# Projections of the last graph set, and their store, moved ahead of the first attention queries and of the fetch of set 2

## The chip, the cores and the metric

The kernel runs on all 8 cores of one Trainium2 chip. Each core works on 16 of the 128 graphs and no data passes between cores. The time of a run is the device time of the slowest core in microseconds; three runs of the kernel before gave 264.59, 264.76 and 267.27, median 264.76.

## The reference

`x` is 128 graphs of 128 nodes with 128 features, `adj` a 0/1 matrix for each graph. Four residual layers follow one another, each on the rectified layer norm of `x`:

```python
h = relu(layernorm(x)); x = x + L0(h, adj)   # gated graph network, 3 GRU steps
h = relu(layernorm(x)); x = x + L1(h, adj)   # additive attention, softmax over rows
h = relu(layernorm(x)); x = x + L2(h, adj)   # additive attention, softmax over columns
h = relu(layernorm(x)); x = x + L3(h, adj)   # transformer block
# L3:
allowed = (adj > 0) | (adj^T > 0) | eye
q, k, v = split(h @ Wqkv.T + bqkv)           # 8 heads of 16
scores = where(allowed, (q / 4) k^T, -inf); ctx = softmax(scores) v
y = layernorm(h + ctx @ Wo.T + bo)
out = layernorm(y + relu(y @ W1.T + b1) @ W2.T + b2)
```

The change lies in L3, where the projections end and the attention begins.

## The kernel before

**Tiling.** A core's 16 graphs are 4 sets (0 to 3) of 4 graphs. A set is 128 partitions by 512 columns. There is no scheduler: `write_engines` (line 1630) writes out the order of each engine's instructions by hand, and semaphores tie the engines together. An engine that waits holds all that stands behind it in its own list.

**Projections of a set** (`project`, line 929). TensorE makes queries (line 1015), keys (line 1019), values (line 1025) and the mask of allowed pairs (lines 1001 to 1005). ScalarE writes the float16 high part of queries and keys (line 1049) and a copy of it (line 1055), takes the values (line 1060), and turns the mask into `barred` (line 1040). VectorE (`lows`, line 1073) writes the low part, what float16 lost. The three parts lie in a staging buffer, of which there are three (`RING`), so set 3 uses the buffer of set 0 again.

**Through DRAM.** The attention needs the parts in another layout. On the sync engine's queue (SP), `store(p)` (line 955) writes the queries and the keys of set p to DRAM, 384 KB each; `fetch(p)` (line 964) waits for that store to land (line 961) and reads it back in four DMAs of 192 KB.

**Attention** (`attend`, line 1090). A unit is one graph and four of the eight heads: 8 units for a set, 32 in all. It is done twice. First by query: `by_query(n)` puts barred and scores into bank A or B (lines 1126, 1132), and VectorE takes the row maxima (line 1234). When a set's 8 maxima are there, TensorE turns them (line 1158), VectorE makes the shift from them (lines 1243, 1245), and SP writes the shift into the query tile with four DMAs of 4 KB (`give_shift`, line 1116). Then by key: `by_key` waits for all four of these DMAs to land, 

```python
            if u == 0:
                pe.wait_ge(shift_in[m], 64)
```

computes the scores again with the shift in them into banks C, D, E, and ScalarE takes the exponentials; `weigh` multiplies with the values, `turn_back` turns the result. The queries run 13 units ahead (`START`, `AHEAD`): query units 0 to 12 are done before the loop over the units starts, unit 8 being the first of set 1, which waits for the fetch of set 1. Query unit 13 stands just before the first by-key unit.

**The order around the change.** On TensorE, the projections of set 3 are spread through query units 7 to 12; on VectorE the lows of set 3 follow maximum 8; on SP the store of set 3 follows the fetches of sets 1 and 2 and the shift of set 0.

After the attention comes the feed-forward part, one set after another, on all engines.

Of the kernel before, what the change touches and what calls it, by code (L numbers as in the profile page):

```python
# [1578 lines left out]
def program(nc, io, out):  # L1579
    sems = []  # L1580
    with ExitStack() as kept:
# [34 lines left out]
        with ExitStack() as late:  # L1616
# [4 lines left out]
            with ExitStack() as middle:  # L1621
                proj = project(nc, maker(middle, "proj"), w, norm, links, hT, hT_ready, wt, att, scr, q, k, v, h,
                               barred, banks)
            ffn = feed_forward(nc, maker(late, "ffn"), out, w, x_sb, ctx, h, proj, attn, banks)
        write_engines(nc, w, x_sb, adj, wt, gru, att, proj, attn, ffn)
    nc.clear_and_free_semaphores(sems)
    nc.all_engine_barrier()


def write_engines(nc, w, x_sb, adj, wt, gru, att, proj, attn, ffn):  # L1630

    UNITS = attn.UNITS
    ALL_UNITS = SETS * UNITS

    FIRST, START, AHEAD = 9, 13, 13
    HEAD = ALL_UNITS - AHEAD + 1

    def queries_by(n):

        return min(START + 2 * n, AHEAD + n, ALL_UNITS + 1)  # L1640

    with nc.Block() as block:
        @block.sync
        def _(sp):
            gru.load(sp)
            wt.fill_others(sp)
            moves, shifts, results = proj.sync(sp), attn.sync(sp), ffn.sync(sp)
            moves.store(0)
            moves.fetch(0)
            moves.store(1)  # L1650
            moves.store(2)
            moves.fetch(1)
            moves.fetch(2)
            shifts.give_shift(0)
            moves.store(3)
            moves.fetch(3)
            for m in range(1, SETS):
                shifts.give_shift(m)
            for e in range(len(ffn.ENDS)):
                results.store(e)  # L1660
            results.finish()

        @block.gpsimd
        def _(pool):
            wt.constants(pool)
            wt.fill_first(pool)
            g, a, p, f = gru.gpsimd(pool), att.gpsimd(pool), proj.gpsimd(pool), ffn.gpsimd(pool)
            g.run(a.mask)
            for slot in range(2 * SETS):
                a.slot(slot)  # L1670
            p.begin()
            for slot in range(2 * SETS, 2 * SETS + STREAMS + 1):
                a.slot(slot)
            for slot in range(SETS):
                p.residual(slot)
            f.begin()
            f.first_root(0)
            f.first_norm(0)
            f.first_root(1)
            for slot in range(SETS):  # L1680
                f.slot(slot)
            for e in range(SETS - 1, len(ffn.ENDS)):
                f.second_norm(e)

        @block.tensor
        def _(pe):
            g, a, p, t, f = gru.tensor(pe), att.tensor(pe), proj.tensor(pe), attn.tensor(pe, proj), ffn.tensor(pe)
            g.run()
            pe.wait_ge(wt.scores_ready, 1)
            a.score(0)  # L1690
            a.make_wh(0)
            g.to_nodes(SETS - 1)
            g.to_features(SETS + 1)
            for slot in range(1, 2 * SETS):
                a.slot(slot, a.turn_h if slot < 2 * SETS - 1 else lambda _: p.turn_h(0))
            for slot in range(SETS - 1):
                p.queries(slot)
                p.keys(slot)
                if slot == 0:
                    a.stay_awake(2 * SETS - 1)  # L1700
                p.turn_h(slot + 1)
                if slot == 0:
                    a.weigh(2 * SETS - 1)
                p.values(slot)
                p.mask(slot)

            t.queries(0, 8)
            p.queries(SETS - 1)
            t.queries(8, 9)
            p.keys(SETS - 1)  # L1710
            t.queries(9, 10)
            p.values(SETS - 1)
            t.queries(10, 12)
            p.mask(SETS - 1)
            t.queries(12, START)
            for n in range(ALL_UNITS + 1):
                t.queries(queries_by(n), queries_by(n + 1))
                t.unit(n)
                if n == HEAD:
                    f.turn_ctx(0)  # L1720
                if n == HEAD + 2:
                    f.project_ctx(0)
                if n == HEAD + 3:
                    f.turn_ctx(1)
                if n == HEAD + 5:
                    f.project_ctx(1)
                if n == HEAD + 8:
                    f.turn_y(0)
            for slot in range(SETS):
                f.slot(slot, meanwhile=(lambda: t.unit(ALL_UNITS + 2)) if slot == 0 else None)  # L1730

        @block.scalar
        def _(act):
            wt.load(act)
            g, a, p, t, f = gru.scalar(act), att.scalar(act), proj.scalar(act), attn.scalar(act), ffn.scalar(act)
            g.run(take_next=lambda: a.take_h(0))
            a.load_exp()
            for slot in range(2 * SETS):
                a.slot(slot, a.take_h if slot < 2 * SETS - 1 else lambda _: p.take_h(0))
            a.slot(2 * SETS, None)  # L1740
            for slot in range(SETS):
                p.slot(slot, meanwhile=(lambda: a.slot(2 * SETS + 1, None)) if slot == 0 else None)
            for n in range(ALL_UNITS):
                t.unit(n)
                if n == HEAD:
                    f.take_ctx(0)
                if n == HEAD + 3:
                    f.take_ctx(1)
                if n == HEAD + 8:
                    f.take_y(0)  # L1750
            for slot in range(SETS):
                f.slot(slot)

        @block.vector
        def _(dve):
            g, a, t, f = gru.vector(dve), att.vector(dve), attn.vector(dve, proj), ffn.vector(dve)
            p = proj.vector(dve)
            g.run()
            a.slot(0)
            g.result(SETS - 2)  # L1760
            g.result(SETS - 1)
            for slot in range(1, 2 * SETS):
                a.slot(slot)
            a.slot(2 * SETS)
            for slot in range(STREAMS):
                a.slot(2 * SETS + slot + 1, lows=lambda: p.lows(slot))
            for slot in range(STREAMS, SETS - 1):
                p.lows(slot)
            t.query_maxima(0, FIRST)
            p.lows(SETS - 1)  # L1770
            t.query_maxima(FIRST, START)
            t.clear()
            head = {3: lambda: f.first_sum(0), 4: lambda: f.first_statistics(0), 5: lambda: f.first_moments(0),
                    7: lambda: f.norm_y(0), 8: lambda: f.first_sum(1), 9: lambda: f.first_statistics(1),
                    10: lambda: f.halve_y(0), 11: lambda: f.first_moments(1)}
            for n in range(ALL_UNITS + 3):
                t.query_maxima(queries_by(n), queries_by(n + 1))
                t.unit(n)
                if n - HEAD in head:
                    head[n - HEAD]()  # L1780
            for slot in range(SETS):
                f.slot(slot)
            f.last_ends()
# [51 lines left out]
```

## Time and profile before

| | |
|---|---|
| runs of the kernel before | 264.59, 264.76, 267.27 us |
| the profiled execution, its own time | 263.2 us |
| its span (slowest core, 5) | 261.4 us |
| spans of the eight cores | 255.6 to 261.4 us |
| busy on core 5 | PE 216.5, DVE 204.2, ACT 135.0, POOL 87.8 us |
| DMA queue 1 (SP's and ACT's hardware DMAs) | 14.75 MB, 20.1% of 16 engines' span |
| chain that ended last | PE 31%, DVE 30%, DMA 12%, issue 11%, ACT 9% |

A span runs from a core's first to its last instruction; the profiled execution's own time is 1.8 us longer than its span. PE is TensorE, DVE VectorE, ACT ScalarE, POOL GpSimd, SP SyncE. Averages over the span say little here, since the stages have different limits; the stretch around the change goes from about 144 us (store of set 0) to about 177 us. The granted clock tells the level of TensorE's clock: 1.00 is 2.4 GHz, 0.50 is 1.2 GHz.

### The profile page before, as it was taken

The numbers are of one execution on the slowest core, as the hardware profiler recorded it, in microseconds if no ns is written. First come the engines' busy times: TensorE is split into PE (matmuls) and PEld (weight loads), VectorE is DVE, ScalarE is ACT, GpSimd is POOL, SyncE is SP. The second block draws the span as 40 slices with busy tenths as digits, with TensorE's granted clock in tenths as the row PEclk, the third lists the DMA queues.
The fourth block names the chain that finished last, engine by engine and source line by source line (L and its number), as shares of the span: only waits on it lengthen the run. The fifth ranks groups of instructions, "written<-read, shape, count | busy, mean of one in ns | idle before, by whom it ended". The sixth has DMA issues, their size and how long they took to land.

```text
span 261.4 us, 4690 instructions; the slowest of 8 cores (255.6 to 261.4 us)
## 1 busy us (share of the span) xinstructions
PE 216.5 (83%) x1652; PEld 135.9 (52%) x1652; DVE 204.2 (78%) x599; ACT 135.0 (52%) x292; POOL 87.8 (34%) x89
## 2 busy tenths in 40 slices
PE   5489898889998867778789966699999999977780
PEld 1144544445443555657676543366666666773670
DVE  0577999998989795687999956387776487999983
ACT  1026655566565673888879951253435555422230
POOL 8110434332275841113111397000000053472641
PEclk9658999999999998999999999799999999997996
DMA  5989910000000000000000498863000000000111
GB/s 124 281 175 418 393 48 0 3 0 1 3 1 0 0 3 0 0 3 3 1 0 3 142 240 208 139 186 60 3 3 3 4 3 3 0 3 38 43 41 41
DMA packets 8216, 17.09 MB, mean 65 GB/s; under 512 B 1280, under 2 KB 4608, under 8 KB 8064
## 3 DMA queue, kind: packets, MB, share of 16 engines
q1 hardware_dynamic: 7760, 14.75, 20.1%
q10 hardware_dynamic: 432, 2.04, 2.9%
q8 instruction: 13, 0.21, 0.4%
q14 instruction: 11, 0.09, 0.1%
HBM read 7.28 MB, written 4.19 MB: 44 GB/s over the span
## 4 chain that ended last, share of the span: by engine, by line
PE 31%; DVE 30%; DMA 12%; issue 11%; ACT 9%; SPq 2%; POOL 2%; DVEq 1%; POOLq 0%; ACTq 0%
DMA adj<-in_adj 6%; DMA k_scratch<-proj_k 4%; DVE ffn_xo L1542 4%; DVE norm_z L153 3%; ACT att_probs L733 3%; DVE gru_rn L504 3%; DVE gru_state L534 3%; DVE gru_split L462 2%; PE bankH L1192 2%; DVE gru_kept L529 2%; PE bankF L1182 2%; DMA k<-k_scratch 2%; PE bankG L1182 2%; SPq L964 2%; DVE gru_split L460 1%
## 5 line engine op out<-in xcount | busy, mean ns | idle before, releaser
L142 POOL TENSOR_TENSOR norm_rstd<-norm_vareps,minus_half 128x4 f32<-128x4 f32 x16 | 16.3, 1018 | 52.6 <-DVE norm_vareps L128 52.6
L142 POOL TENSOR_TENSOR ffn_norm_rstd<-ffn_norm_vareps,minus_half 128x4 f32<-128x4 f32 x4 | 4.1, 1032 | 53.5 <-DVE ffn_norm_vareps L128 53.5
L118 DVE BATCH_NORM_STATS2 norm_stats<-x_sb 128x6 f32<-128x128 f32 x64 | 13.9, 280 | 9.4 <-DMA x_sb<-in_x 9.1
L551 POOL TENSOR_TENSOR gru_zh<-gru_z,gru_state 128x512 f32<-128x512 f32 x8 | 10.2, 1270 | 21.3 <-ACT gru_z L433 21.3
L1234 DVE TENSOR_REDUCE attn_top<-bankA 128x4 f32<-128x512 f32 x16 | 11.0, 685 | 8.0 <-PE bankA L1132 7.6
L1234 DVE TENSOR_REDUCE attn_top<-bankB 128x4 f32<-128x512 f32 x16 | 11.0, 686 | 5.0 <-PE bankB L1132 4.9
L153 DVE TENSOR_SCALAR norm_z<-x_sb,norm_mv,norm_rstd 128x128 f32<-128x128 f32 x48 | 14.2, 359 | 0.8 <-POOL norm_rstd L142 0.7
L551 POOL TENSOR_TENSOR gru_zh<-gru_z,gru_first 128x512 f32<-128x512 f32 x4 | 5.1, 1268 | 22.9 <-ACT gru_z L433 22.9
L1542 DVE SCALAR_TENSOR_TENSOR ffn_xo<-ffn_centred,ffn_rstd,ffn_lifted 128x128 f32<-128x128 f32 x16 | 11.6, 776 | 1.2 <-DVE ffn_centred L1529 1.2
L1126 PE MATMUL bankA<-barred,minus_ident 128*128 128x512 bf16 x16 | 6.3, 396 | 5.9 <-DMA k<-k_scratch 5.1
L440 ACT ACTIVATE gru_n<-gru_arg,b_in 128x512 f32<-128x512 f32 x12 | 8.7, 722 | 3.1 <-DVE gru_arg L508 3.0
L1212 ACT ACTIVATE attn_probs<-bankE 128x512 f32<-128x512 f32 x10 | 6.0, 597 | 8.3 <-PE bankE L1132 8.3
L1459 ACT ACTIVATE ffn_hidden<-bankC,pack 128x512 f32<-128x512 f32 x4 | 2.7, 687 | 14.3 <-PE bankC L1410 14.3
L1212 ACT ACTIVATE attn_probs<-bankD 128x512 f32<-128x512 f32 x11 | 6.6, 597 | 6.9 <-PE bankD L1132 6.9
L1212 ACT ACTIVATE attn_probs<-bankC 128x512 f32<-128x512 f32 x11 | 6.6, 597 | 6.3 <-PE bankC L1132 6.3
L1435 PE MATMUL bankG<-pack,ffn_hidden 128*128 128x128 f32 x80 | 9.8, 275 | 0.0
L1435 PEld LDWEIGHTS bankG<-pack,ffn_hidden 128*128 128x128 f32 x80 | 9.6, 192 | 0.2
L430 ACT ACTIVATE gru_r<-bankD,b_rz 128x512 f32<-128x512 f32 x6 | 4.1, 688 | 10.6 <-PE bankD L344 10.6
L529 DVE TENSOR_TENSOR gru_kept<-gru_keep,gru_n 128x512 f32<-128x512 f32 x12 | 8.2, 687 | 1.5 <-ACT gru_n L440 1.2
L1353 POOL TENSOR_TENSOR ffn_rstd<-ffn_vareps,minus_half 128x4 f32<-128x4 f32 (+1 forms) x5 | 4.5, 907 | 14.1 <-DVE ffn_vareps L1523 14.1
L430 ACT ACTIVATE gru_r<-bankC,b_rz 128x512 f32<-128x512 f32 x6 | 4.1, 688 | 9.2 <-PE bankC L344 9.2
L534 DVE TENSOR_TENSOR gru_state<-gru_kept,gru_zh 128x512 f32<-128x512 f32 x12 | 8.3, 692 | 0.1
(336 smaller groups left out, 699.2 us busy)
## 6 DMA issues: line engine op xcount, KB each, us to landing
q<-q SPq DMA_DIRECT2D x7, 512.0 KB, 17.7
k<-k SPq DMA_DIRECT2D x3, 512.0 KB, 16.3
q_scratch<-proj_q SPq DMA_DIRECT2D x4, 384.0 KB, 4.0
k_scratch<-proj_k SPq DMA_DIRECT2D x4, 384.0 KB, 4.4
q<-q_scratch SPq DMA_DIRECT2D x8, 192.0 KB, 4.6
k<-k_scratch SPq DMA_DIRECT2D x8, 192.0 KB, 4.7
pack<-in_pack ACTq DMA_DIRECT2D x1, 1030.5 KB, 12.0
x_sb<-in_x SPq DMA_DIRECT2D x4, 256.0 KB, 14.1
```

Source lines behind the costliest of these rows:

```text
L118: nc.vector.bn_stats(norm.stats[i % 2][:, g, :], x[:, graph(g)])
L142: nc.gpsimd.tensor_tensor(norm.rstd[s][:], norm.vareps[s][:], w["minus_half"][:], ALU.pow).then_inc(norm.rstd_ready, 1)
L153: inst = nc.vector.tensor_scalar(z[:, graph(g)], x[:, graph(g)], norm.mv[s][:, g, 0:1], norm.rstd[s][:, g:g + 1], ALU.subtract, ALU.mult)
L440: nc.scalar.activation(n[s][:], arg[s][:], ACT.Tanh, bias=w["b_in"][:], scale=1 / GATE_SCALE).then_inc(n_ready, 1)
L529: nc.vector.tensor_tensor(kept[s][:], keep[s][:], n[s][:], ALU.mult).then_inc(kept_done, 1)
L534: nc.vector.tensor_tensor(state[s][:], kept[s][:], zh[s][:], ALU.add).then_inc(state_ready, 1)
L551: nc.gpsimd.tensor_tensor(zh[s][:], z[s][:], h_of(k, s)[:], ALU.mult).then_inc(zh_ready, 1)
L1182: inst = nc.tensor.matmul(o_b[go % 2][32 * j:32 * j + HD + 1, par * P:(par + 1) * P], v[:, go, 2 * j + par, :], probs[n % RING][:, graph(j ...
L1212: nc.scalar.activation(probs[n % RING][:], s2_b[n % RING][:], ACT.Exp).then_inc(probs_ready, 1)
L1234: nc.vector.reduce_max(out, s1_b[u % 2][:].rearrange("p (a n) -> p a n", a=PAIRS), AX.X).then_inc(top_ready, 1)
L1435: inst = nc.tensor.matmul(out_bank(f, g)[:, graph(g)], hidden[s][:, b, graph(g)], w["Wff2_T"][:, b, :], start=first and b == 0 and g == gr ...
L1542: inst = nc.vector.scalar_tensor_tensor(out=xo[s][:, graph(g)], in0=centred2[s][:, graph(g)], scalar=rstd2[s][:, g:g + 1], in1=lifted[s][: ...
```

## The change

On SP the store of set 3 goes ahead of the fetch of set 2. On TensorE the projections of set 3 go ahead of query unit 0, but for the values, which follow unit 1, and the mask, which follows unit 3. On VectorE the lows of set 3 go ahead of maximum 0. No instruction is added or dropped.

```diff
-    FIRST, START, AHEAD = 9, 13, 13
+    START, AHEAD = 13, 13
...
             moves.store(1)
             moves.store(2)
             moves.fetch(1)
+            moves.store(3)
             moves.fetch(2)
             shifts.give_shift(0)
-            moves.store(3)
             moves.fetch(3)
...
-            t.queries(0, 8)
             p.queries(SETS - 1)
-            t.queries(8, 9)
             p.keys(SETS - 1)
-            t.queries(9, 10)
+            t.queries(0, 2)
             p.values(SETS - 1)
-            t.queries(10, 12)
+            t.queries(2, 4)
             p.mask(SETS - 1)
-            t.queries(12, START)
+            t.queries(4, START)
...
-            t.query_maxima(0, FIRST)
             p.lows(SETS - 1)
-            t.query_maxima(FIRST, START)
+            t.query_maxima(0, START)
```

SP's queue from the last fetch of set 1 to the fetch of set 3; `proj_q160` and `proj_k160` are the staging buffers that set 3 uses, `q20` the query tile of set 2, `q00` and `q01` those of set 0:

```order
 L964 DMA k1<-k_scratch 48x1x2048
+L955 DMA q_scratch<-proj_q160 128x3x512
+L955 DMA k_scratch<-proj_k160 128x3x512
 L964 DMA q20<-q_scratch 48x1x2048
 L964 DMA k2<-k_scratch 48x1x2048
...
 L1116 DMA q00<-attn_shift0 1x16x128 x2
 L1116 DMA q01<-attn_shift0 1x16x128 x2
-L955 DMA q_scratch<-proj_q160 128x3x512
-L955 DMA k_scratch<-proj_k160 128x3x512
 L964 DMA q30<-q_scratch 48x1x2048
```

The two stores of set 3 passed the four fetches of set 2 and the four shift DMAs of set 0, which now stand behind them.

VectorE from the lows of set 2 to the shift of set 0 (`attn_top0` holds the maxima of set 0):

```order
 L1073 SCALAR_TENSOR_TENSOR proj_k162<-bankC,pack,proj_k162 128x512
+L1073 SCALAR_TENSOR_TENSOR proj_q160<-bankF,pack,proj_q160 128x512
+L1073 SCALAR_TENSOR_TENSOR proj_k160<-bankD,pack,proj_k160 128x512
 L1234 TENSOR_REDUCE attn_top0<-bankA 128x4
 L1234 TENSOR_REDUCE attn_top0<-bankB 128x4
...
 L1245 SCALAR_TENSOR_TENSOR attn_shift0<-bankB,attn_shift0 32x128
 L1234 TENSOR_REDUCE attn_top1<-bankA 128x4
-L1073 SCALAR_TENSOR_TENSOR proj_q160<-bankF,pack,proj_q160 128x512
-L1073 SCALAR_TENSOR_TENSOR proj_k160<-bankD,pack,proj_k160 128x512
 L1234 TENSOR_REDUCE attn_top1<-bankB 128x4
```

The two lows of set 3 passed nine maxima and the two instructions of the shift of set 0.

TensorE behind the mask of set 2, the rows that the change puts there (`hT1` is the rectified norm of set 3, `k0`, `q00` and `q01` are keys and queries of set 0):

```order
 L1005 MATMUL bankH<-identb,links 128x128 x4
+L1015 MATMUL bankF<-hT1,pack 128x512
+L1019 MATMUL bankD<-hT1,pack 128x512
 L1126 MATMUL bankA<-barred,minus_ident 128x512
 L1132 MATMUL bankA<-k0,q00 128x128 x4
 L1126 MATMUL bankB<-barred,minus_ident 128x512
 L1132 MATMUL bankB<-k0,q01 128x128 x4
+L1025 MATMUL bankG<-pack,hT1 128x128 x4
```

Queries and keys of set 3 passed query units 0 to 8, so that no projection stands any longer between the first query unit of set 1 and the first by-key unit.

## Rows read from the trace of the kernel before

**Rows 1.** Spans and mean granted clock of the cores.
```profile
core 5: 261.4 us, clock 0.947
```
**Rows 2.** Timeline of TensorE, core 5: start us, us, instruction, idle before and releaser.
```profile
155.05 0.39 PE L1126 MATMUL bankA<-barred,minus_ident 128*128 128x512 bf16 x1 [1.08 <-DMA k<-k_scratch]
...
160.30 1.08 PE L1015 MATMUL bankF<-hT,pack 128*128 128x512 f32 x2
161.25 0.28 PE L1158 MATMUL bankB<-ident,attn_top 128*32 128x128 f32 x1
165.59 0.61 PE L1126 MATMUL bankA<-barred,minus_ident 128*128 128x512 bf16 x1 [4.05 <-DMA k<-k_scratch]
...
166.41 2.02 PE L1019 MATMUL bankD<-hT,pack 128*128 128x512 f32 x2
...
172.65 0.38 PE L1126 MATMUL bankC<-barred,minus_ident 128*128 128x512 bf16 x1
```
**Rows 3.** Chain of waits, core 5: start us, us, what.
```profile
151.46 6.85 DMA k_scratch<-proj_k
```
**Rows 4.** Busy time in stretches, core 5: width, the engines' busy us, clock, DMA share, GB/s.
```profile
164.00:166.00 2.00, 0.41 (x2) 0.14 (x3) 0.00 (x0) 0.00 (x0) 0.00 (x0) 0.81 1.05 178
166.00:168.00 2.00, 2.00 (x7) 1.01 (x6) 1.34 (x2) 0.00 (x0) 0.00 (x0) 0.50 1.02 172
168.00:170.00 2.00, 2.00 (x15) 1.41 (x14) 0.76 (x3) 1.47 (x3) 0.00 (x0) 0.84 0.42 53
170.00:200.00 30.00, 29.76 (x379) 18.53 (x377) 23.16 (x55) 12.78 (x22) 0.00 (x0) 1.00 0.22 55
```
**Rows 5.** Timeline of SP, core 5: start us, us of the issue, which DMA.
```profile
150.17 0.58 SPq L964 DMA_DIRECT2D k<-k_scratch  x1
...
154.17 0.42 SPq L955 DMA_DIRECT2D k_scratch<-proj_k  x1
158.33 0.55 SPq L964 DMA_DIRECT2D q<-q_scratch  x1
...
162.64 0.58 SPq L964 DMA_DIRECT2D k<-k_scratch  x1
163.26 2.43 SPq L1116 DMA_DIRECT2D q<-attn_shift  x4
169.81 0.37 SPq L955 DMA_DIRECT2D q_scratch<-proj_q  x1
170.33 0.38 SPq L955 DMA_DIRECT2D k_scratch<-proj_k  x1
```
**Rows 6.** Issues from 150.17, 154.17, 162.64, 163.26, 165.1, 170.33 us: KB, us to landing.
```profile
k<-k_scratch SPq DMA_DIRECT2D x1, 192.0 KB, 4.8
...
k_scratch<-proj_k SPq DMA_DIRECT2D x1, 384.0 KB, 5.8
...
k<-k_scratch SPq DMA_DIRECT2D x1, 192.0 KB, 7.3
...
q<-attn_shift SPq DMA_DIRECT2D x1, 4.0 KB, 6.7
...
q<-attn_shift SPq DMA_DIRECT2D x1, 4.0 KB, 6.1
...
k_scratch<-proj_k SPq DMA_DIRECT2D x1, 384.0 KB, 3.0
```
**Rows 7.** Timeline of ScalarE and VectorE, core 5, where the projections end.
```profile
154.47 0.69 ACT L1040 ACTIVATE barred<-bankH,bar_bias 128x512 bf16<-128x512 f32 x1
...
155.70 0.69 DVE L1234 TENSOR_REDUCE attn_top<-bankA 128x4 f32<-128x512 f32 x1 [2.74 <-PE bankA L1132]
...
160.51 0.69 DVE L1234 TENSOR_REDUCE attn_top<-bankB 128x4 f32<-128x512 f32 x1
...
161.89 0.28 DVE L1245 SCALAR_TENSOR_TENSOR attn_shift<-bankB,attn_shift 32x128 f16<-32x128 f32 x1
166.66 0.69 DVE L1234 TENSOR_REDUCE attn_top<-bankA 128x4 f32<-128x512 f32 x1 [4.49 <-PE bankA L1132]
```
**Rows 8.** Core 0: timeline of TensorE, and busy time in stretches.
```profile
159.55 0.39 PE L1126 MATMUL bankA<-barred,minus_ident 128*128 128x512 bf16 x1 [2.34 <-DMA k<-k_scratch]
...
160.00:162.00 2.00, 2.00 (x6) 0.63 (x4) 1.35 (x2) 0.00 (x1) 0.00 (x0) 0.53 1.03 178
```

## The prediction

> **What bounds the kernel now.** I read the cores first: core 5 is the slowest, with a span of 261.4 us [rows 1], so all that follows is read on it. Then the chain of waits and TensorE's timeline around the change. TensorE idles 4.05 us until query unit 8 starts at 165.59, released by the fetch of set 1 [rows 2]. The reader is to see there that this wait is the DMA queue's: the fetch could be issued only at 158.33 [rows 5], when the store of set 1, issued at 151.46, had taken 6.85 us to land [rows 3]. From 165.59 to 172.65, the first by-key unit, TensorE does query units 8 to 13 and what is left of the projections of set 3. From there the stretch is TensorE's own: it is busy 29.76 of 30 us from 170 to 200 at granted clock 1.00 [rows 4]. So a shift of the first by-key unit is a shift of the end, and the question is at what time after the change that unit can start.
>
> Two things release it: TensorE coming to it, and the four shift DMAs of set 0 having landed. The second is the view that decides. These DMAs are issued from 163.26 on, directly behind the fetches of set 2 [rows 5], 4 KB each, and yet take 6.7 us (the first) and 6.1 us (the last, issued near 165.1) to land [rows 6]: at 169.96 and about 171.2. The last fetch of set 2 lands at 162.64 + 7.3 = 169.94 [rows 5, 6]. The shifts thus wait behind set 2 in a saturated queue (DMA share 1.05 and 1.02 up to 168 us [rows 4]). Before the change they are 172.65 - 171.2 = 1.4 us early. That is all the room there is.
>
> **Part 1, the projections on TensorE.** Removed between unit 8 and the by-key unit: the keys at half clock, 2.02 us for their two instructions [rows 2], with the ScalarE and VectorE steps that maximum 9 waited for, and values and mask. Afterwards units 8 to 13 only alternate with VectorE's maxima, at some 0.7 us each (the eight maxima of set 0 start between 155.70 and 160.51, seven steps of 0.69 us [rows 7]). Maximum 8 starts at 166.66 [rows 7], so maximum 11 ends about 166.66 + 4 x 0.69 = 169.4 and unit 13 about 170.2. At half clock a query unit costs at most 0.9 us (0.61 us for its first instruction, then four), six of them 5.4 us, so 171.0 at the latest. Taken alone this part makes TensorE ready 172.65 - 170.2 = 2.4 us earlier.
>
> What it adds ahead of unit 0: queries and keys, 0.95 us each (160.30 to 161.25 [rows 2]), 1.9 in sum, of which 1.08 us fall into the present wait for the fetch of set 0 [rows 2], so unit 0 starts some 0.6 us late. On VectorE the lows of set 3 go first; ScalarE is busy with the mask of set 2 until 155.1 [rows 7], makes the two high parts in some 1.3 us, and maximum 0 starts near 157.1 in place of 155.70. Values and mask lie largely beside VectorE's maxima; I give the mask 0.3 us. The shift of set 0, ready at 162.2 [rows 7], is then ready at about 163.8. The cover of these 1.6 us is the wait for the fetch of set 1, which does not move (its issue at 158.33 hangs on the store of set 1 alone), and SP, which reaches the shifts only later (next part). Cost: nothing. The DMA queue covers it by several us, and if the cover were gone it would cost up to 1.6 us.
>
> **Part 2, the store on the DMA queue.** After fetch 1 has been issued (end 160.78 or so) the two stores of set 3 are issued; their inputs are there at about 157.4. They hold SP 2 x 0.52 us (169.81 to 170.33 [rows 5]), so the fetches of set 2 go out from 161.85, the shifts from 164.3 to 166.8. These issue times are hidden, since the queue is still full. What is not hidden is the work of the two stores, 768 KB, which now lies ahead of set 2 and of the shifts. Its price: the last fetch of set 0 lands at 150.17 + 4.8 = 154.97, and the stores of sets 1 and 2, back to back behind it, have landed at 154.17 + 5.8 = 159.97 [rows 5, 6]: 5.0 us for two, 2.5 us each. Lower bound: store 1 landed at 151.46 + 6.85 = 158.31, so 1.66 us for the second of the pair. Upper bound: store 3 alone, in an empty queue, takes from 169.81 to 170.33 + 3.0 = 173.33, 3.5 us with its latency. I take 2.5, since the queue is as full here as there. The shifts land at 171.2 + 2.5 = 173.7, and the by-key unit starts there: **+1.1 us** against 172.65 (bounds +0.2 and +2.1).
>
> As to a page price: by the Trainium skill, "DMA: Bandwidth & Descriptors", section "Where 436 GB/s comes from", the ceiling is 435 GB/s, which would be 1.8 us for a store as an estimate, and the sum +0.4 us; no row here shows a store at that speed.
>
> The 2.4 us of part 1 are thus not received: TensorE arrives at 170.2 and waits 3.5 us for the shifts. Fetch 2 lands near 172.4 and is needed three units after the by-key start, some 4 us later; fetch 3, whose store has long landed, goes out directly behind the shifts. Neither is late.
>
> **Part 3, the clock.** On core 5 an idle time of 4.05 us was followed by clock 0.50, on core 0 already one of 2.34 us, with 0.53 in the stretch behind it [rows 2, 4, 8]. The new idle time, 3.5 us, lies between the two, and follows a stretch in which TensorE is busy only about two thirds. What a low stretch costs dense work is the granted share that is missing: on core 5, 2 x (0.19 + 0.50 + 0.16) = 1.7 us (from 0.81, 0.50 and 0.84 [rows 4]). Before the change it fell mainly on work ahead of the by-key unit. Afterwards it falls in part on units 0 to 2, where TensorE is the bound. Bounds 0 and 1.7; I take 1.0, as the low level may begin before the wait has ended. **+1.0 us.**
>
> **Sum**: +1.1 + 1.0 = +2.1 us. The profiled execution goes from 263.2 to 265.3. The median of the runs shown, 264.76, lies 1.56 above it, so I forecast 264.76 + 2.1 = **266.9 us**. The rest of the kernel has the same work in the same order and moves along.
>
> **Rivals.**
>
> *The shifts do not wait behind the store.* Then TensorE's readiness decides: by-key at 170.2, no long idle time, -2.4 us, 262.4 us. It speaks for it that the DMAs are small. Against it, first shift and last fetch of set 2 land within 0.02 us of each other [rows 5, 6] though the shift is a fiftieth of the size. It decides if the shifts land before 172.65. By the Trainium skill, the page "DMA: Bandwidth & Descriptors", section "Queues, rings and completion order", an engine takes descriptors in ring order, but a later one may finish before an earlier one, and completion on one issuing queue is not first in, first out; by that rule the shifts could overtake and the time be 262.4. The trace does not show such overtaking. Chance 0.07.
>
> *The queue's delay just fills the room.* Store 3 costs 1.66 us or little more, and the clock holds or falls in the wait: between 0 and +0.8, about 265.1 us. For it: the second store of a pair did land 1.66 us after the first. Against: reads and writes in turn kept the queue as slow as it was. Chance 0.22.
>
> *The full clock loss on top of a full store.* Store 2.8 to 3.5 us, or the low level starting just as the shifts land: +1.4 + 1.7 = +3.1 us, up to +3.8: 267.9 to 268.6 us. With eight cores and the slowest counting, this is not remote. Chance 0.30.
>
> The forecast itself, between +0.8 and +2.7, has 0.41.
>
> **Numbers.** Range 264.0 to 268.9: the bounds of the sum are +0.2 and +3.8 (265.0 and 268.6), widened below for partial overtaking, above for the scatter of the runs. Left out is the -2.4 case and the tails. About 1%, 2.65 us, is what can be told from no change. Faster by more than that would need more than the 2.4 us of part 1: 0.04. Slower by more is the third rival and a little of the forecast: 0.31. Within: 0.65.
>
> **What the new profile would show.** Right if the by-key unit in bank C has an idle time of 2 to 4 us before it, released by a shift DMA, with shifts that took 7 us or more to land, the last near 173.7; if query units 8 to 13 take some 4.6 us; if the granted clock is low near 172 to 176. Wrong if the by-key unit follows unit 13 without a wait (then I am too slow by up to 4.5 us), if the fetch of set 1 lands at another time, or if the clock stays at 1.00 (then +1.1 remains).

## The result and the profile after

The changed kernel takes 267.8 us in the median of 12 runs (266.15 to 269.29), the kernel before 264.67 in its own 12 (263.58 to 267.27). The ratio is 1.0099, 95% interval 1.007 to 1.0127: slower by 2.6 us by that ratio, and by 3.1 us between the medians. Forecast were 266.9 us and +2.1. The ratios here and below leave out the runs in which one die ran at a lower clock, so they are not the quotients of the medians beside them.

The profiled execution of the change took 269.29 us, with a span of 267.5 us on core 3. Its whole span against 261.4 [rows 1] would mislead: on core 3 of the change the store of set 0 is issued at 145.92, where the median core of before issues it at 141.8, and all up to there is the same code. So I measure each core from that store, and take the median of the eight cores. This table is worked out from the timelines of TensorE and SP of all cores; the turns are the matmuls of line 1158.

| us after the store of set 0, median core | before | after |
|---|---|---|
| query unit 0 starts | 10.7 | 11.5 |
| turn of the maxima of set 0 | 16.9 | 18.6 |
| query unit 8 starts (fetch of set 1 has landed) | 20.6 | 21.0 |
| first by-key unit starts | 27.5 | 29.2 |
| turn of set 1 | 30.8 | 34.5 |
| turn of set 3 | 54.3 | 58.1 |
| from the turn of set 3 to the end of the span | 62.3 | 62.3 |

The loss lies wholly between query unit 0 and the turn of set 1, +3.7 us: +1.6 up to the first by-key unit, and the three units behind it take 5.0 us in place of 3.2. What follows takes as long as before. The table of one execution says +3.8 and the ratio from 12 runs says +2.6; the table shows where the time goes, the runs how much it is.

The chain of waits of the changed kernel, core 3, in order of time (start us, us, what):

```profile
154.04 6.23 DMA k_scratch<-proj_k
...
162.79 0.51 SPq L955
...
163.41 0.43 SPq L955
...
169.06 7.86 DMA q<-attn_shift
176.92 0.05 issue
176.97 0.61 PE bankC L1126
177.58 0.43 PE bankC L1132 x4
```

The last shift DMA is a link of the chain now, which it was not before. The two issues of line 955 ahead of it are the store of set 3. TensorE's timeline on the same core, to be read beside [rows 2]:

```profile
157.80 0.39 PE L1126 MATMUL bankA<-barred,minus_ident 128*128 128x512 bf16 x1 [0.60 <-DMA k<-k_scratch]
...
164.55 0.28 PE L1158 MATMUL bankB<-ident,attn_top 128*32 128x128 f32 x1 [0.79 <-DVE attn_top L1234]
168.49 0.61 PE L1126 MATMUL bankA<-barred,minus_ident 128*128 128x512 bf16 x1 [3.66 <-DMA k<-k_scratch]
...
172.99 0.61 PE L1126 MATMUL bankB<-barred,minus_ident 128*128 128x512 bf16 x1
176.97 0.61 PE L1126 MATMUL bankC<-barred,minus_ident 128*128 128x512 bf16 x1 [3.13 <-DMA q<-attn_shift]
```

Before, the by-key unit in bank C had no idle time in front of it. Now it waits 3.13 us for a shift, and on the eight cores 2.4 to 5.3 us. The shifts' own rows (issued from 167.21, the last at 169.06), as in [rows 6]:

```profile
q<-attn_shift SPq DMA_DIRECT2D x1, 4.0 KB, 7.8
...
q<-attn_shift SPq DMA_DIRECT2D x2, 4.0 KB, 7.7
```

The first of these four DMAs takes 7.8 us here, against 6.7 in [rows 6]. Over the eight cores the first takes 5.1 to 7.8 us and the last 5.2 to 7.9.

And the clock in stretches of 2 us on core 3, as in [rows 4]:

```profile
174.00:176.00 2.00, 0.00 (x0) 0.00 (x0) 1.04 (x3) 0.00 (x0) 0.00 (x0) 1.00 1.07 186
176.00:178.00 2.00, 1.03 (x6) 0.71 (x7) 0.00 (x0) 0.00 (x0) 0.00 (x0) 0.73 0.88 154
178.00:180.00 2.00, 2.00 (x19) 1.10 (x16) 0.69 (x1) 0.85 (x2) 0.00 (x0) 0.50 0.05 8
180.00:182.00 2.00, 2.00 (x29) 1.04 (x22) 0.98 (x2) 0.95 (x2) 0.00 (x0) 0.92 0.00 0
```

After an idle stretch at granted clock 1.00 (174 to 176 us) the clock falls to 0.50 just as the dense by-key work starts; the first matmul there takes 0.61 us in place of 0.38 [rows 2].

### The profile page after: what moved, and what is told of

Its sections match the earlier page's. It is cut to its first block, busy times and chain, and to the rows that moved or that the text cites. A ratio compares the mean times of both kernels' runs of the same rounds, so it can differ in the third digit from the quotient of the medians.

```text
span 267.5 us, 4690 instructions; the slowest of 8 cores (259.1 to 267.5 us)
## 1 busy us (share of the span) xinstructions
PE 218.1 (82%) x1652; PEld 136.9 (51%) x1652; DVE 204.7 (77%) x599; ACT 135.0 (50%) x292; POOL 88.1 (33%) x89
## 3 DMA queue, kind: packets, MB, share of 16 engines
q1 hardware_dynamic: 7760, 14.75, 20.2%
q10 hardware_dynamic: 432, 2.04, 2.9%
## 4 chain that ended last, share of the span: by engine, by line
DVE 32%; PE 29%; DMA 13%; issue 11%; ACT 9%; SPq 3%; POOL 2%; DVEq 1%; POOLq 0%
DMA adj<-in_adj 7%; DVE ffn_xo L1542 4%; DVE norm_z L153 3%; DMA q<-attn_shift 3%; ACT att_probs L733 3%; DVE gru_rn L504 3%; DVE gru_state L534 3%; DVE gru_split L462 2%; DMA k_scratch<-proj_k 2%; PE bankH L1192 2%; PE bankF L1182 2%; DVE gru_kept L529 2%; SPq L964 2%; PE bankG L1182 2%; DVE h L153 2%
## 5 line engine op out<-in xcount | busy, mean ns | idle before, releaser
L142 POOL TENSOR_TENSOR norm_rstd<-norm_vareps,minus_half 128x4 f32<-128x4 f32 x16 | 16.3, 1018 | 51.6 <-DVE norm_vareps L128 51.6
L551 POOL TENSOR_TENSOR gru_zh<-gru_z,gru_state 128x512 f32<-128x512 f32 x8 | 10.2, 1271 | 21.3 <-ACT gru_z L433 21.3
L1126 PE MATMUL bankA<-barred,minus_ident 128*128 128x512 bf16 x16 | 7.0, 439 | 4.6 <-DMA k<-k_scratch 4.3
```

What stands on the lines that cost most here:

```text
L142: nc.gpsimd.tensor_tensor(norm.rstd[s][:], norm.vareps[s][:], w["minus_half"][:], ALU.pow).then_inc(norm.rstd_ready, 1)
L551: nc.gpsimd.tensor_tensor(zh[s][:], z[s][:], h_of(k, s)[:], ALU.mult).then_inc(zh_ready, 1)
```

## The experiments

The theory: the change has two halves that pull apart. The order on TensorE and VectorE makes TensorE ready early; the order on SP puts 768 KB of transfer ahead of the shifts, TensorE idles for them, and the idle time costs clock on top. The rivals: the reordered projections themselves cost; the position in the queue is nothing to so small a DMA; the low clock has another source.

**The engines' half alone.** Against the changed kernel:

```diff
             moves.fetch(1)
-            moves.store(3)
             moves.fetch(2)
             shifts.give_shift(0)
+            moves.store(3)
             moves.fetch(3)
```

> The change on TensorE and VectorE alone; on SP the store of set 3 stays behind the shift of set 0, as before. Theory (the shifts wait behind the store in the DMA queue): the shifts land as early as before, about 26.7 us after the issue of the store of set 0, TensorE is ready before that, and the first by-key unit starts some 1 us earlier than before in place of 1.6 us later; a low clock may eat up to 1.7 us of it. Time between 263.2 and 265.5 us, at any rate 2 us or more under the full change's 267.8. Rival (the reordered projections on TensorE and VectorE are what costs): 267 us or more, as the full change.

Measured: 263.9 us, ratio to before 0.9977 (0.9936 to 1.0018). The interval holds no change, so the same kernel ran again:

> The change on TensorE and VectorE alone once more, on a chip shared with the run above, to narrow its interval (0.9936 to 1.0018). By the stage table it starts the first by-key unit 1.2 us earlier than before: ratio 0.993 to 0.997. Rival (nothing of it reaches the end): 0.998 to 1.002.

Measured: 263.43 us, ratio 0.9929 (0.9896 to 0.9963). In the two profiles the first by-key unit starts 26.3 and 26.9 us after the store of set 0 (27.5 before), the three units behind it take 3.16 us, and the turn of set 3 comes at 53.0 and 53.6. The rival falls: neither run comes near the 267 us of the full change, and the second shows this half to be faster than before, which the first alone could not. TensorE now waits for the shifts for 0 to 2.1 us over the cores of both profiles; core 2 of the first of the two, TensorE's timeline:

```profile
162.47 0.39 PE L1126 MATMUL bankA<-barred,minus_ident 128*128 128x512 bf16 x1 [1.33 <-DMA k<-k_scratch]
...
167.85 0.39 PE L1126 MATMUL bankC<-barred,minus_ident 128*128 128x512 bf16 x1 [0.53 <-DMA q<-attn_shift]
```

5.4 us from query unit 8 to the by-key unit, against 7.1 before [rows 2] and 8.5 on core 3 of the change; the wait is 0.53 us and the clock is full.

**The queue's half alone**, against the kernel before:

```diff
             moves.fetch(1)
+            moves.store(3)
             moves.fetch(2)
             shifts.give_shift(0)
-            moves.store(3)
             moves.fetch(3)
```

> The change on SP alone; TensorE and VectorE in the order of before, so the projections of set 3 still end about 170 us and the store of set 3, the fetch of set 2 and the shift of set 0 all wait for them. Theory: SP is held until the lows of set 3 are there, the shifts are issued some 3.6 us after the store (near 173 to 176) and land near 177: 4 to 7 us slower than before, 269 to 272 us. Rival (position in the queue does not matter to the shifts): 265 us.

Measured: 274.22 us in the median of four runs, ratio 1.0299 (1.0203 to 1.0396). By the ratio it is 7.9 us slower than before (5.4 to 10.5), where I expected 4 to 7. The rival falls. SP stands at the store until the lows of set 3 are there, and all behind it is late; core 5, SP and then TensorE:

```profile
157.82 0.58 SPq L964 DMA_DIRECT2D k<-k_scratch  x1
165.95 0.37 SPq L955 DMA_DIRECT2D q_scratch<-proj_q  x1
...
169.46 2.42 SPq L1116 DMA_DIRECT2D q<-attn_shift  x4
```

```profile
176.37 0.61 PE L1126 MATMUL bankC<-barred,minus_ident 128*128 128x512 bf16 x1 [7.43 <-DMA q<-attn_shift]
```

The by-key unit starts 34.6 us after the store of set 0, 7.1 later than before, and loses 1.8 us more to the clock behind it (4.99 in place of 3.22 for three units). I had left the clock out of that expectation. So the order of SP needs the order of the engines, but not the other way round.

**The store's bytes, twice.** The store of set 3 is written a second time, to a spare place, ahead of the fetch of set 2 (SP waits for it at the very end, long after it has landed):

```diff
             moves.store(3)
+            moves.store_again(3)
             moves.fetch(2)
```

> The full change with the 768 KB of the store of set 3 written a second time, to a spare place, right behind the first and ahead of the fetch of set 2. Theory (a store's transfer time on the queue is added to the shifts' landing): the wait for the shifts grows by one more store, 2 to 2.8 us, and the time by as much: 269.8 to 271 us. Rival (what costs is a fixed thing, not the bytes ahead of the shifts): within 0.7 us of 267.8.

Measured: 269.54 us, ratio 1.0219 (1.0148 to 1.0289), whose interval lies wholly above the change's 1.007 to 1.0127. On core 5 the wait for the shifts is 6.39 us (the helper's lines stand 7 lower in this kernel):

```profile
175.75 0.61 PE L1133 MATMUL bankC<-barred,minus_ident 128*128 128x512 bf16 x1 [6.39 <-DMA q<-attn_shift]
```

From the start of query unit 8, that is from the landing of fetch 1, to the first by-key unit it takes 10.2 us in the median core, against 8.3 with one store: 1.9 us for one store more. That is somewhat under the 2 to 2.8 us expected. Part of it does not show from the store of set 0 (29.5 against 29.2 us), as fetch 1 landed 1.6 us earlier in this profile; counted from the issue of fetch 1 the by-key unit comes at 17.3 us in place of 16.3, only 1.0 later. By the ratios one store more costs 3.2 us, with a wide interval. So a store ahead of the shifts costs them 1 to 3 us, and the rival of a fixed cost falls.

This run adds two things at once: 768 KB, and two more issues on SP, so that the shifts are issued 1.8 us later than in the change and do not take longer from there (4.8 to 7.2 us). That bytes and not issue time are the price is argued from the engines: on core 5 the 16 DMA engines show a share of 0.96 or more in every stretch from 158.6 to 170.6 us and 0.84 to 0.94 from there to the landing, so an earlier issue would have found them with the same work. No run separates the two.

**The shifts on a queue of their own.** SP's order as in the change, but ScalarE issues the four shift DMAs of set 0:

```diff
             moves.fetch(2)
-            shifts.give_shift(0)
             moves.fetch(3)
...
+            attn.sync(act).give_shift(0)
             for n in range(ALL_UNITS):
                 t.unit(n)
```

> The full change, but the four shift DMAs of set 0 are issued by ScalarE on its own DMA queue, which is empty there, so they stand behind nothing of SP's. Theory (order within SP's queue delays them): they land 2 to 4 us after their issue at about 164, TensorE finds them landed, no wait for a shift ahead of the first by-key unit, which starts 3 us or more earlier than in the full change: 262.5 to 264.5 us. Rival (the 16 DMA engines are saturated, whatever the queue): the shifts take 6 us or more here too, and the time stays within 1 us of 267.8.

Measured: 267.48 us, ratio 1.0137 (1.0067 to 1.0207). **The theory in this form falls**, the rival holds: the time shows no gain. (The profiled execution, 264.89 us, is the fastest of the seven; its stages flatter this kernel.) The shifts take 4.7 to 8.0 us to land from a queue that holds nothing else. The reader can see why in the packets that each queue moved, core 5, where ScalarE issued the shifts from 159.56 to 162.04. The first row is the stretch 159.5 to 162, the next two 162 to 164, the last two 164 to 166 us; q1 is SP's queue, q10 ScalarE's, in the kernel before too, where q10 moved 2.04 MB and the 14.75 MB are SP's alone (packets, MB, share of 16 engines):

```profile
q1 hardware_dynamic: 577, 0.80, 113.1%
...
q1 hardware_dynamic: 122, 0.38, 100.7%
q10 hardware_dynamic: 13, 0.00, 1.3%
...
q1 hardware_dynamic: 113, 0.34, 93.8%
q10 hardware_dynamic: 115, 0.01, 9.6%
```

No packet of the shifts moves up to 162, 13 of 128 up to 164 and the other 115 after it, 2 to 4 us after their issue; the last lands at 167.7, where TensorE is released:

```profile
167.72 0.39 PE L1126 MATMUL bankC<-barred,minus_ident 128*128 128x512 bf16 x1 [3.23 <-DMA q<-attn_shift]
```

So it is not SP's list alone that holds the shifts, but the 16 DMA engines, which work for both queues and are full. By these rows, what counts is how much work the engines still have by the time the shift is issued. By the Trainium skill, "DMA: Bandwidth & Descriptors", section "Issuing engines are not separate DMA queues", DMAs from different engines end on the same 16 DMA engines and another issuing engine saves little more than the issue time; these rows agree. Its section "Queues, rings and completion order" says that a DMA engine alternates between the queues that have work; by that the shifts should have passed some of SP's transfers, and these rows show at most little of it. Why an engine takes the other queue's work so late (how much it has taken over in advance, say) is not shown by these runs.

**TensorE kept busy in the wait.** The change, with 12 matmuls that nobody reads:

```diff
                 t.queries(queries_by(n), queries_by(n + 1))
+                if n == 0:
+                    t.stay_awake(12)
                 t.unit(n)
```

> The full change, with 12 matmuls of 128x512 bf16 whose result nobody reads, between query unit 13 and the first by-key unit, so that TensorE works in place of idling for the shifts. At full clock they take 2.6 us and fit into the wait of 2.4 to 5.3 us, at half clock 5.1 us, and some of it would then delay the first by-key unit. Theory (the idle wait also costs clock: from the first by-key unit to the turn of the maxima of set 1 it took 5.0 us with the change in place of 3.2): that stretch falls to some 3.2 to 4 us and the time by about 1 us, 266.3 to 267.3 us. Rival (the low clock comes from the sparse query units ahead of the wait): the stretch stays near 5 us or the filler itself runs at half clock, and the time is 268 us or more.

Measured: 266.75 us, ratio 1.0024 (0.9991 to 1.0058), below the change's interval. The three units behind the wait take 3.16 us again, on every core, and the turn of set 3 comes at 55.3 in place of 58.1. TensorE's timeline, core 4:

```profile
172.53 2.75 PE L1206 MATMUL bankE<-barred,minus_ident 128*128 128x512 bf16 x12
176.45 0.39 PE L1126 MATMUL bankC<-barred,minus_ident 128*128 128x512 bf16 x1 [1.17 <-DMA q<-attn_shift]
```

By the ratios some 2.0 of the 2.6 us are given back (0.0075 of 264.7). In the table 1.8 us of the 3.8 lost were clock; the other 1.0 us by which this profile is ahead of the change's is for the most part an earlier landing of fetch 1 (query unit 8 at 20.1 in place of 21.0), which the filler did not bring. So half of the loss by the table, and up to three quarters by the ratios, was clock, and the idle wait was its cause, as the same units run at full clock once the wait is filled. A part of the wait is still there, up to 2.0 us. The rival of the sparse query units falls: they are as sparse here.

**The shift issued first.** If the work ahead of a shift is what counts, issue it with less ahead:

```diff
             moves.fetch(1)
-            moves.store(3)
-            moves.fetch(2)
             shifts.give_shift(0)
+            moves.fetch(2)
+            moves.store(3)
             moves.fetch(3)
```

> The change on TensorE and VectorE, and on SP the shift of set 0 directly behind the fetch of set 1, then the fetch of set 2, the store of set 3, the fetch of set 3. Theory (the shifts take long because the 16 DMA engines work through all that was issued earlier, on whatever queue): issued with nothing but the fetch of set 1 ahead, they land about 3 us after their issue, near 25.5 us after the store of set 0 at the latest, TensorE does not wait for them and the first by-key unit starts some 24.5 to 25.5 us after that store (27.5 before, 29.2 in the full change), at clock 1.00. The fetch of set 2 goes out 3 us later and must not be late for query unit 16. Time 262 to 264.5 us. Rival (a DMA of 4 KB into one partition is slow by itself beside other work): the wait for the shifts stays at 2 us or more.

Measured: 266.14 us, ratio 1.0029 (1.0000 to 1.0059). The mechanism is right, the time is not. The shifts land in 2.2 us (first) and 1.8 us (last) on core 6, in 1.7 to 3.0 us over the eight cores, and no core waits for them:

```profile
q<-attn_shift SPq DMA_DIRECT2D x1, 4.0 KB, 2.2
...
q<-attn_shift SPq DMA_DIRECT2D x1, 4.0 KB, 1.8
```

So the rival of a slow small DMA falls; the by-key unit starts 25.9 us after the store of set 0 in the median. But the turn of set 3 comes at 55.4, 1.1 us later than before. A new wait, core 6, by-key unit 8:

```profile
180.34 0.39 PE L1126 MATMUL bankE<-barred,minus_ident 128*128 128x512 bf16 x1 [2.09 <-DMA q<-attn_shift]
```

```profile
171.07 0.28 DVE L1245 SCALAR_TENSOR_TENSOR attn_shift<-bankB,attn_shift 32x128 f16<-32x128 f32 x1
```

```profile
172.15 0.55 SPq L964 DMA_DIRECT2D q<-q_scratch  x1
...
174.65 3.21 SPq L1116 DMA_DIRECT2D q<-attn_shift  x4
```

VectorE had the shift of set 1 ready at 171.35, but SP stood at the fetch of set 3, waiting for its store, issued the fetch up to 174.6, and only then the shift, which came behind 768 KB more.

**The same on SP alone**, with the engines in the order of before:

```diff
             moves.fetch(1)
+            shifts.give_shift(0)
             moves.fetch(2)
-            shifts.give_shift(0)
             moves.store(3)
             moves.fetch(3)
```

> Only SP is changed against the kernel before: shift of set 0 directly behind the fetch of set 1. TensorE and VectorE as before. Theory (before the change TensorE, with the projections of set 3 between query units 8 and 12, sets the start of the first by-key unit, and the shifts have 1.0 to 1.9 us of room): the shifts land some 4 us earlier and nothing comes of it, within 0.7 us of before. Rival (the queue already set the pace before the change): 1.5 us or more faster.

Measured: 264.95 us, ratio 0.9969 (0.9928 to 1.0011): no change that can be told, as the theory has it. The interval reaches down to 1.9 us faster, so by the time alone the rival's 1.5 us are not excluded. The traces speak against it: on none of the eight cores, neither here nor in the kernel before, does TensorE idle ahead of the first by-key unit, though the last shift lands 2.3 us earlier here, counted from the issue of fetch 1. In the kernel before TensorE sets the by-key start and the shifts have room. The new wait at by-key unit 8 is here too, 1.3 to 2.0 us on four cores.

**Two more orders of SP**, with the engines as in the change. First, against the change:

```diff
             moves.store(3)
-            moves.fetch(2)
             shifts.give_shift(0)
+            moves.fetch(2)
             moves.fetch(3)
```

> TensorE and VectorE as in the change; SP: fetch of set 1, store of set 3, shift of set 0, fetch of set 2, fetch of set 3. The store fills the time in which SP would wait for the shift's values, the shift has 1.5 MB ahead of it in place of 2.3, and the fetch of set 3 can be issued early, so that the shift of set 1 is not held on SP (it was with the shift first: TensorE idle 1.9 to 2.1 us at by-key unit 8). Theory: the first by-key unit starts some 24.5 to 25.5 us after the store of set 0 (27.5 before, 29.2 with the full change), without a wait of 1 us or more for a shift there or at unit 8, and the turn of set 3's maxima 51.5 to 52.5 us after that store (54.3 before, 58.1 with the full change): 2 us faster than before, ratio 0.990 to 0.995. Rival (the fetch of set 2 is now late for query unit 16, or any order of this queue costs the same in sum): TensorE waits for the fetch of set 2 for 1 us or more and the ratio is 0.997 or over.

Measured: 264.58 us, ratio 0.9973 (0.9936 to 1.0011). The rival holds: the by-key unit starts at 23.8, earlier than ever, and the turn of set 3 comes at 54.5, as before. What is late now is the fetch of set 2. Core 0:

```profile
165.73 0.39 PE L1126 MATMUL bankC<-barred,minus_ident 128*128 128x512 bf16 x1 [0.73 <-DMA q<-attn_shift]
...
171.96 0.39 PE L1126 MATMUL bankA<-barred,minus_ident 128*128 128x512 bf16 x1 [2.78 <-DMA k<-k_scratch]
```

Then, against the run with the shift first:

```diff
             moves.fetch(2)
             moves.store(3)
+            shifts.give_shift(1)
             moves.fetch(3)
-            for m in range(1, SETS):
+            for m in range(2, SETS):
```

> TensorE and VectorE as in the change; SP: fetch of set 1, shift of set 0, fetch of set 2, store of set 3, shift of set 1, fetch of set 3. It is the run with the shift first, but the shift of set 1 no longer stands behind the wait of the fetch of set 3 for its store. Theory: the idle time of 1.9 to 2.1 us ahead of by-key unit 8 goes, and the turn of set 3's maxima comes 52 to 53.5 us after the store of set 0 (55.4 with the shift first, 54.3 before): ratio to before 0.990 to 0.996. Rival (the fetch of set 3, now issued after the shift of set 1, is late for query unit 24, as that of set 2 was in the last run): TensorE waits there for 1 us or more and the ratio is 0.997 or over.

Measured: 263.19 us, ratio 0.9941 (0.9908 to 0.9975). The turn of set 3 comes at 52.8, 1.5 us before that of the kernel before, and unit 8 no longer waits. The fetch of set 2 is still late, on core 5 by this much:

```profile
174.26 0.39 PE L1126 MATMUL bankA<-barred,minus_ident 128*128 128x512 bf16 x1 [2.42 <-DMA k<-k_scratch]
```

This order and the engines' half alone beat both kernels; their intervals overlap (0.9908 to 0.9975, 0.9896 to 0.9963), and the runs don't say which is better. The first run of the engines' half (up to 1.0018) could not be told from the kernel before.

The stages together, median core, us after the store of set 0 (the run of SP's order with the old engines is left out, as its profiled execution took 2.1 us more than the median of its runs):

| kernel | query unit 8 | by-key | three units | turn of set 3 | ratio |
|---|---|---|---|---|---|
| before | 20.6 | 27.5 | 3.2 | 54.3 | 1 |
| the change | 21.0 | 29.2 | 5.0 | 58.1 | 1.0099 |
| engines' half (two runs) | 20.8, 20.5 | 26.3, 26.9 | 3.2 | 53.0, 53.6 | 0.9977, 0.9929 |
| queue's half | 20.4 | 34.6 | 5.0 | 62.9 | 1.0299 |
| store twice | 19.4 | 29.5 | 5.2 | 58.5 | 1.0219 |
| shift on ScalarE's queue | 20.6 | 28.8 | 4.5 | 56.3 | 1.0137 |
| kept busy | 20.1 | 28.6 | 3.2 | 55.3 | 1.0024 |
| shift first | 20.9 | 25.9 | 3.2 | 55.4 | 1.0029 |
| store, then shift | 19.6 | 23.8 | 3.2 | 54.5 | 0.9973 |
| both shifts early | 19.4 | 23.8 | 3.2 | 52.8 | 0.9941 |

Query unit 8 moves by 1.6 us between profiles of kernels that are alike up to there, so single numbers of this table are good to about a microsecond; the ratios rest on many runs.

## Why the prediction was right

The sign, the place and the two causes came out, and near enough the size: +2.1 us forecast, +2.6 by the ratio. Both terms of the sum were a little small, and the reason given for the first was too narrow. Step by step:

- **What bounds.** That a shift of the first by-key unit is a shift of the end held for this delay: from the turn of set 3 to the end it is 62.3 us before and after. It does not hold for an early start: with the store and then the shift, the by-key unit started 3.7 us earlier and the turn of set 3 came no earlier, as the fetch of set 2 was then late.
- **Part 1, readiness.** "The cover of these 1.6 us" was right in size: the turn of set 0 came 1.7 us later, query unit 0 0.8 (0.6 forecast). TensorE's readiness, about 170.2 on the old time axis or 4.6 us after unit 8, was nearer its upper end: on core 3 the clock was at 0.50 from unit 8 on, and unit 13 starts 172.99 - 168.49 = 4.5 us after it and ends near 5.3. It did not matter, as TensorE waited anyway.
- **Part 2, the store's price.** Forecast 2.5 us on the queue, 1.1 behind the room. From query unit 8 to the by-key start the change takes 8.3 us in the median core. Before, the last shift landed some 5.6 us after unit 8 on core 5 (171.2 - 165.59). So the landing moved by 2.7 us; the by-key start, by the store of set 0, by 1.6. The doubled store gave 1.0 to 1.9 us for one in the traces. The term was right in kind and a little small in effect. Its lower bound, 1.66 us, was no price of a store: stores 1 and 2 were in flight together, and the time between two such landings does not measure the work of one.
- **Part 2, the reason.** It was put as an order within SP's queue. That was too narrow: from ScalarE's queue the shifts were no faster. The number did not depend on it, but a remedy would have.
- **Part 3, the clock.** +1.0 taken from 0 to 1.7; the table shows 5.0 - 3.2 = 1.8 us, just above the upper bound. This is the most mis-sized term: I thought the low level might start early and be spent in the wait. The clock fell in or near the end of it, so that most of it fell on dense work. Filling the wait gave back all 1.8 us of that stretch.
- **The rivals.** The shifts that overtake: not seen, neither in one queue nor from another. The delay that just fills the room: no. The third rival, full clock loss and full store at +1.4 + 1.7 = +3.1, is what the one profiled execution looks like (+1.6 and +1.8, +3.8 in all by the table), and the difference of the medians is +3.1 too; the ratio's +2.6 lies between it and the forecast, inside the forecast's +0.8 to +2.7. That the number fell to the forecast and not to this rival, which had 0.30, is in part luck.
- **The signs in the profile.** The idle time ahead of the by-key unit (2.4 to 5.3 us for 2 to 4), its release by a shift and the low clock behind it were as forecast. The landing times were not quite: 7 us or more was right for the last shift on five of the eight cores only.
- **What I had not seen** is that the change is a loss by one half only. The 2.4 us of readiness in part 1 were worked out and called not received; the conclusion that this half alone would be faster was not drawn.

## What to carry to other kernels

Where a small DMA is waited for and the DMA engines are full, its price is the work that they were given before it and have not yet done, on any queue: count the bytes issued shortly ahead of it, and look for its landing time in the row of the issues, not at its size. A reorder that makes an engine ready early only pays if what it next waits for is not put back by the same reorder; test the halves alone, here 0.6 to 1.9 us faster (only the second of two runs clear of noise) and 7.9 us slower by their ratios. And an idle wait ahead of dense matmuls has a second price in the clock, here 1.8 us behind a wait of 2.4 to 5.3; moving the store, fetch and shift about only passed the lateness from one to the other; with both shifts ahead of what is needed later the kernel gained, though the fetch of set 2 stayed late.

## What the runs showed of the hardware that I had not expected

A 4 KB DMA issued on a queue that was otherwise empty did not pass the transfers of the other queue: 128 small packets issued from 159.6 to 162.0 us began to move only after 162, 115 of them after 164, while the other queue kept all 16 engines at 94% to 113%. Issued with only a nearly drained fetch ahead, the same DMAs landed in 1.8 to 2.2 us on core 6 and in 1.7 to 3.0 over all cores.
